# Expert weights requested in the order in which their buffers are freed, and routing placed a round earlier

### Which function is being tuned?

```python
scores = sigmoid(x @ router_w.T)
_, topk_idx = top_k(scores + e_bias[None, :], 4)
topk_w = take_along_axis(scores, topk_idx, axis=1)
topk_w = topk_w / (topk_w.sum(axis=-1, keepdims=True) + 1e-20)
combine = zeros((512, 16)).at[arange(512)[:, None], topk_idx].add(topk_w)

def step(acc, xs):
    gu_w, d_w, c = xs
    g, u = split(x @ gu_w.T, 2, axis=1)
    return acc + c[:, None] * (silu(g) * u @ d_w.T)
routed = scan(step, 0, (gate_up_proj, down_proj, combine.T))
shared = silu(x @ shared_gate_w.T) * (x @ shared_up_w.T) @ shared_down_w.T
out = x_before + routed + shared
```

### What does the change do?

Gate requests for block b+1 now stand ahead of the down requests for block b in SyncE's program; the first block's gates are requested before the loop, the last block's down part after it. The ranks product moves from TensorE's round 1 to round 0, the table of places from VectorE's round 2 to the end of round 0, and ScalarE splits all four gate pieces of the shared expert before the router's scores. The choice of experts marks the taken ones in one instruction each, and makes `chosen` once at the end. At the end each gather has a semaphore of its own. The helper functions allow shared tiles behind the blocks (`FIRST < TM`); with `FIRST = 4` and `TM = 4` there are none, and rounds and loads are numbered as before.

```diff
+FIRST = 4
+LOADS = BLOCKS + 1 + (FIRST < TM)
...
     def choose(dve):
         link = linker(dve)
-        link(nc.vector.memset(chosen[:], 0.0))
...
             link(nc.vector.tensor_tensor(mine, first[:], by_token(best), ALU.is_equal))
-            link(nc.vector.tensor_tensor(chosen[:], chosen[:], mine, ALU.add))
-            if j < TOP - 1:
-                link(nc.vector.tensor_scalar(first[:], mine, -3.0e38, None, ALU.mult))
-                link(nc.vector.tensor_tensor(left[:], left[:], first[:], ALU.add))
+            link(nc.vector.scalar_tensor_tensor(out=left[:], in0=mine, scalar=-3.0e38, in1=left[:], op0=ALU.mult, op1=ALU.add))
+        link(nc.vector.tensor_scalar(chosen[:], left[:], -1.0e38, None, ALU.is_lt))
...
+        def block_of(i):
+            return i - FIRST if FIRST <= i < FIRST + BLOCKS else None
...
         def load_of(i):
-            return max(0, i - TM + 1)
+            return min(max(0, i - FIRST + 1), BLOCKS + 1)
...
+        def begins_load(i):
+            return is_round(i) and i > 0 and load_of(i) != load_of(i - 1)
...
                 sp.wait_ge(r["table_ready"], 2)
-                with sp.Fori(0, BLOCKS) as b:
+                which = sp.value_load(r["expert"][0:1, 0:1], min_val=0, max_val=E - 1)
+                for q in range(GP):
+                    sp.wait_ge(lo_gu[q], 1)
+                    load_gu(q, which).then_inc(in_gu[q], 16)
+                with sp.Fori(0, BLOCKS - 1) as b:
+                    which = sp.value_load(r["expert"][0:1, bass.ds(b + 1, 1)], min_val=0, max_val=E - 1)
+                    skip = dict(cond=sp.value_load(r["fresh"][0:1, bass.ds(b + 1, 1)], min_val=0, max_val=1))
+                    for q in range(GP):
+                        sp.wait_ge(lo_gu[q], b + 2)
+                        load_gu(q, which).then_inc(in_gu[q], 16)
                     which = sp.value_load(r["expert"][0:1, bass.ds(b, 1)], min_val=0, max_val=E - 1)
                     skip = dict(cond=sp.value_load(r["fresh"][0:1, bass.ds(b, 1)], min_val=0, max_val=1))
-                    for q in range(GP):
-                        sp.wait_ge(lo_gu[q], b + 1)
-                        load_gu(q, which).then_inc(in_gu[q], 16)
                     for j in range(IK):
                         sp.wait_ge(lo_dn[j], b + 1)
                         load_dn(j, which).then_inc(in_dn[j], 16)
...
+                which = sp.value_load(r["expert"][0:1, BLOCKS - 1:BLOCKS], min_val=0, max_val=E - 1)
+                skip = dict(cond=sp.value_load(r["fresh"][0:1, BLOCKS - 1:BLOCKS], min_val=0, max_val=1))
+                for j in range(IK):
+                    sp.wait_ge(lo_dn[j], BLOCKS)
+                    load_dn(j, which).then_inc(in_dn[j], 16)
...
             @block.gpsimd
...
+                for q in range(GP):
+                    pool.wait_ge(lo_gu[q], LOADS)
+                for j in range(IK):
+                    pool.wait_ge(lo_dn[j], LOADS)
...
             @block.scalar
...
-                for q in range(2):
+                for q in range(GP):
                     split_gu(0, q)
                 r["copies"](act)
                 r["scores"](act)
-                for q in range(2, GP):
-                    split_gu(0, q)
...
             @block.vector
...
-                    if i == 2:
-                        r["places"](dve)
...
                         nc.vector.tensor_tensor(h_f[:], up[i % 2][:], silu[:], ALU.mult).then_inc(h_ready, 1)
+                    if i == 0:
+                        r["places"](dve)
...
                 for m in range(TM):
-                    dve.wait_ge(in_y[m], 16 * TOP)
                     for j in range(TOP):
                         n = TOP * m + j
+                        dve.wait_ge(in_y[n], 16)
...
             @block.tensor
...
-                    if i == 1:
+                    if i == 0:
                         r["ranks"](pe)
```

More of the change, by code:

```diff
@@ L1595 @@
 BLOCKS = TOK * TOP // P + E * (P - 1) // P
-LOADS = BLOCKS + 1
+FIRST = 4
+LOADS = BLOCKS + 1 + (FIRST < TM)
 ROUNDS = TM + BLOCKS
@@ L1819, in experts, with tile_of, tiles_until, is_round @@
         y_banked, y_shared, y_copied, x_done, stored = sem("y_banked"), sem("y_shared"), sem("y_copied"), sem("x_done"), sem("stored")
-        in_y = [sem(f"in_y{i}") for i in range(TM)]
+        in_y = [sem(f"in_y{i}") for i in range(TOP * TM)]
         x = keep["x"]
         r = router(nc, io, keep, ctx, y[0], y[1], x_bank)
+        def block_of(i):
+            return i - FIRST if FIRST <= i < FIRST + BLOCKS else None
+        def tile_of(i):
+            return i if i < FIRST else i - BLOCKS
         def load_of(i):
-            return max(0, i - TM + 1)
+            return min(max(0, i - FIRST + 1), BLOCKS + 1)
+        def tiles_until(i):
+            return min(i + 1, FIRST) + max(0, i + 1 - FIRST - BLOCKS)
+        def is_round(i):
+            return 0 <= i < ROUNDS
+        def begins_load(i):
+            return is_round(i) and i > 0 and load_of(i) != load_of(i - 1)
+        def ends_load(i):
+            return i == ROUNDS - 1 or load_of(i) != load_of(i + 1)
+        def banked_until(i):
+            return sum(1 for n in range(i + 1) if not ends_load(n))
         with nc.Block() as block:
@@ L1855, in _ @@
                         load_dn(j, which).then_inc(in_dn[j], 16)
+                skip = {}
+                if FIRST < TM:
+                    for q in range(GP):
+                        sp.wait_ge(lo_gu[q], BLOCKS + 1)
+                        load_gu(q, E).then_inc(in_gu[q], 16)
+                which = sp.value_load(r["expert"][0:1, BLOCKS - 1:BLOCKS], min_val=0, max_val=E - 1)
[3 more added lines that the diff above has]
+                    load_dn(j, which).then_inc(in_dn[j], 16)
+                skip = {}
+                if FIRST < TM:
+                    for j in range(IK):
+                        sp.wait_ge(lo_dn[j], BLOCKS + 1)
+                        load_dn(j, E).then_inc(in_dn[j], 16)
                 for m in range(TM):
@@ L1896, in _ @@
                         nc.gpsimd.indirect_dma_start(gathered[n % len(gathered)], None, keep["ys_dram"],
-                                                     bass.IndirectOffsetOnAxis(ap=r["place"][:, j * TM + m:j * TM + m + 1], axis=0)).then_inc(in_y[m], 16)
+                                                     bass.IndirectOffsetOnAxis(ap=r["place"][:, j * TM + m:j * TM + m + 1], axis=0)).then_inc(in_y[n], 16)
             @block.scalar
@@ L1912, in split_dn @@
                         else:
-                            act.wait_ge(y_banked, l + TM - 1)
+                            act.wait_ge(y_banked, l + FIRST - 1)
                     nc.scalar.activation(dn_hi[:, j, :], dn_raw[j], ACT.Copy).then_inc(hi_dn[j], 1)
@@ L1920, in copy_y @@
                 def copy_y(b):
-                    act.wait_ge(y_banked, TM + b + 1)
+                    act.wait_ge(y_banked, FIRST + b + 1)
                     if b >= 2:
@@ L1936, in _ @@
                 for i in range(ROUNDS + 2):
-                    if i - 2 >= TM:
-                        copy_y(i - 2 - TM)
-                    if TM <= i - 1 < ROUNDS:
+                    if i >= 2 and block_of(i - 2) is not None:
+                        copy_y(block_of(i - 2))
+                    if begins_load(i - 1):
                         for j in range(IK):
                             split_dn(load_of(i - 1), j)
-                    more = TM <= i + 1 < ROUNDS
-                    if more:
+                    more = block_of(i + 1) is not None
+                    if begins_load(i + 1):
                         split_gu(load_of(i + 1), 0)
                         split_gu(load_of(i + 1), 1)
-                        rows_high(i + 1 - TM, 0)
+                    if more:
+                        rows_high(block_of(i + 1), 0)
                     if 0 <= i - 1 < ROUNDS:
@@ L1949, in _ @@
                         nc.scalar.activation(ht_hi[:, :, :].rearrange("p k n -> p (k n)"), h_bank[:], ACT.Copy).then_inc(ht_hi_ready, 1)
-                    if more:
+                    if begins_load(i + 1):
                         split_gu(load_of(i + 1), 2)
                         split_gu(load_of(i + 1), 3)
-                        rows_high(i + 1 - TM, 1)
+                    if more:
+                        rows_high(block_of(i + 1), 1)
                     if i < ROUNDS:
-                        if i < TM - 1:
-                            act.wait_ge(gu_banked, i + 1)
+                        if not ends_load(i):
+                            act.wait_ge(gu_banked, banked_until(i))
                         else:
@@ L1978, in rows_low, with add_shared @@
                     nc.vector.tensor_tensor(bx_lo[:, cols], x_bank[:], bx_hi[:, cols].bitcast(F32), ALU.subtract).then_inc(x_lo, 1)
-                def add_shared(m):
-                    dve.wait_ge(y_banked, m + 1)
+                def add_shared(i):
+                    m = tile_of(i)
+                    dve.wait_ge(y_banked, i + 1)
```

(45 more changed lines are left out.)

### What does the profiler show before the change?

The page is one execution under the profiler, slowest core; times in us unless marked ns, Lnnn a source line. Parts: engine busy times, 40 slices in busy tenths (PEclk is TensorE's granted clock), DMA queues, the critical chain, the costliest instruction groups (busy, mean ns, idle before and its releaser), DMA issues. The chain is left out here.

```text
span 3112.6 us, 35218 instructions
## 1 busy us (share of the span) xinstructions
PE 2616.8 (84%) x13333; PEld 1793.4 (58%) x13333; DVE 1612.7 (52%) x1608; ACT 1476.6 (47%) x2201; POOL 269.8 (9%) x172
## 2 busy tenths in 40 slices
PE   6479999999997999999999997878767566566783
PEld 4357777777774444444444445655556565555672
DVE  4553323323323676776677675457445455455654
ACT  2232222222223878777877872256124444444552
POOL 0201221222212000000000000000020000000002
PEclk9779999999998999999999998989888887887886
DMA  3134444454445455533333331362043545544214
GB/s 142 63 129 148 150 156 155 151 163 151 158 147 195 135 195 187 166 120 121 118 119 119 112 95 61 115 156 54 25 191 123 198 171 185 204 158 166 75 48 155
DMA packets 187898, 426.58 MB, mean 137 GB/s; under 512 B 19408, under 2 KB 86608, under 8 KB 185168
## 3 DMA queue, kind: packets, MB, share of 16 engines
q1 hardware_dynamic: 173296, 374.64, 36.6%
q0 software_dynamic: 13536, 49.29, 4.3%
q10 hardware_dynamic: 912, 0.53, 0.1%
HBM read 341.04 MB, written 154.14 MB: 159 GB/s over the span
## 5 line engine op out<-in xcount | busy, mean ns | idle before, releaser
L905 ACT ACTIVATE a_e<-a_score,guard,rstd_all 128x512 f32<-128x512 f32 x1024 | 712.5, 777 | 201.4 <-PE a_score L990 201.4
L1004 PE MATMUL a_acc<-a_e,a_v_in 128*64 128x512 f32 x2048 | 495.4, 605 | 0.0
L990 PE MATMUL a_score<-a_q,a_k_in 64*128 64x512 f32 x3072 | 426.7, 410 | 17.7 <-DMA a_k_in<-k_scratch 17.7
L990 PEld LDWEIGHTS a_score<-a_q,a_k_in 64*128 64x128 f32 x3072 | 270.4, 185 | 271.2 <-ACT a_e L905 206.0
L635 ACT ACTIVATE sums<-c_kp,bias_k 128x512 fp32r<-128x512 f32 x128 | 88.1, 688 | 532.6 <-PE c_kp L767 532.6
L925 DVE TENSOR_TENSOR x_now<-x_now,a_e 128x2048 f32<-128x2048 f32 x120 | 274.6, 2290 | 121.9 <-ACT a_e L905 121.9
L925 DVE TENSOR_TENSOR a_e_more<-a_e_more,a_e 128x2048 f32<-128x2048 f32 x120 | 274.4, 2289 | 115.0 <-ACT a_e L905 114.9
L691 DVE SCALAR_TENSOR_TENSOR sums<-c_kp,bias_k,sums 128x512 fp32r<-128x512 f32 x128 | 96.1, 750 | 407.1 <-ACT x_now L638 407.1
L1004 PEld LDWEIGHTS a_acc<-a_e,a_v_in 128*64 128x64 f32 x2048 | 125.1, 136 | 239.3 <-issue 167.6
L2058 PE MATMUL f_x_bank<-identity,sums 128*128 128x128 f32 x248 | 50.5, 341 | 245.8 <-DVE f_bx_lo L1978 220.4
L611 POOL TENSOR_TENSOR rstd_all<-c_var,c_power 128x64 f32<-128x64 f32 x16 | 168.8, 10548 | 616.7 <-DVE c_var L714 616.7
(11 more groups left out here) (348 smaller groups left out, 4388.1 us busy)
## 6 DMA issues: line engine op xcount, KB each, us to landing
k_scratch<-sums SPq DMA_DIRECT2D x128, 512.0 KB, 2.7
a_k_in<-k_scratch SPq DMA_DIRECT2D x128, 512.0 KB, 3.4
q_t<-in_gate_up_dram SPq DMA_DIRECT2D x64, 768.0 KB, 5.4
w_raw_next<-in_gate_up_dram SPq DMA_DIRECT2D x64, 768.0 KB
w_raw_next<-in_down_dram SPq DMA_DIRECT2D x96, 512.0 KB
vc_scratch<-w_raw_next SPq DMA_DIRECT2D x64, 512.0 KB, 4.2
a_v_in<-vc_scratch SPq DMA_DIRECT2D x128, 256.0 KB, 2.7
c_raw<-in_ctx_t_dram SPq DMA_DIRECT2D x16, 1024.0 KB
```

What stands on the lines that cost most here:

```text
L905: nc.scalar.activation(e[:, b, j, i, :], score[j][t % BANKS][:], ACT.Exp, bias=keep["guard"][:, 2 * p + j, masked:masked + 1], scale=keep[ ...
L990: last = nc.tensor.matmul(score[j][t % BANKS][:], k_in[rows, b, kh, i * P:(i + 1) * P], q[rows, p % 2, part, :], start=(a == 0), stop=(a = ...
L1004: last = nc.tensor.matmul(acc[p % 2][rows, :], v_in[:, b, i, rows], e[:, g % 2, j, i, :], start=(chunk == 0 and i == 0), stop=(chunk == ST ...
```

### What were the times without the change?

| | before |
|---|---|
| median of 3 runs | 3113.57 us (3111.37 to 3115.3) |
| the profiled execution | 3114.36 us, span 3112.6 us |
| busy: PE, DVE, ACT, POOL | 2616.8, 1612.7, 1476.6, 269.8 us |
| granted TensorE clock, mean | 0.914 |
| expert stage | from about 2253 us to the end |
| waits of ACT's gate split for a gate load | 210.7 us |

### Faster or slower?

New time over old: 0.9084, so faster.

The changed kernel takes 2828.07 us (2827.19 to 2829.24, 4 runs) against 3113.51 us (3111.37 to 3115.3, 4 runs): ratio 0.9084, interval 0.9068 to 0.9099, 285 us saved. The predicted 2917 us (2890 to 2965) had the direction and the request order as its cause, but too small a gain. The profiled execution took 2827.53 us, its span is 2825.8 us, its mean granted clock 0.954 (0.914 before).

What follows compares the result with a forecast made beforehand. It took the block rounds as bound by a serial loop, not an engine. Savings of 179 us in the blocks, about 15 in routing and some 3 at the end, together 197, gave 2917 us, 8 in 10 between 2890 and 2965.

Steps and rivals of the forecast that it cites:

- the loop and its two waits: Block rounds: serial loop, TensorE busy 15.2 of about 20 us; gate split waits 7.75 us for loads, VectorE's gate part 3.8 us.
- A round so comes to 16.2 us: Block rounds: VectorE's gate part starts at 2908.4 instead of 2912.2, 3.8 us sooner in a 20.0 us round.
- 15.2 us of TensorE's busy time: Block rounds before the change: TensorE was read as busy 15.2 us in a round of about 20 us.
- 17 us for rounds with a new expert: Block rounds: 17 us where the expert changes (16 rounds), 16 us where it stays (15 rounds).
- 330 GB/s against a full rate of 360: Loads in block rounds: a changing round of 5.6 MB at 17 us wants 330 GB/s; about 360 come at full DMA share.
- 31 new rounds (512 us): Block rounds: 15 and 16 rounds at 16 and 17 us, 512 us where about 691 were spent, 179 us less.
- Routing: 15 predicted: Routing: ranks product a round earlier, so TensorE's 25 us wait for the first scattered rows shrinks by about 15 us.
- The end: 3 predicted: Kernel's end: sums taken up as each gather lands give some 3 us.

### Why was the prediction right in kind and too small?

**Main cause.** The gates of the next block were requested behind the down part of the current one in one in-order queue, though their buffers had been free for 10 us or more of a round of 20 (in one round the last gate piece was split by 2920.03 us, the first piece of the next only from 2930.66). The order of the requests alone, put into the kernel before, took it from 3115.05 to 2848.89 us, and the stretch of 30 blocks from 690.6 to 431.1; all else that the change holds, without it, took the kernel to 3091.1 us and left that stretch at 690.1. The old order cost three things in the block rounds:

- Landing of gate loads behind a new expert, with their traffic: 85 us. That is what the old kernel gained when every load after the first block's was left out (3029.68 us).
- Queue order where nothing is loaded: VectorE's first gate operation came 3.8 us after its last down operation, also in each round of the kernel without those loads, and comes at once now. Over the 29 rounds that have this wait it is about 110 us (the last of the 30 splits no next gates).
- TensorE's clock: in that wait TensorE stood, and the turning of rows and the down product behind it ran at the lower clock, 1.09 and 5.8 us instead of 0.63 and 4.15. Over 29 rounds that is about 61 us.

The three make 257 us of the 259.5 that the 30 blocks lost. Most of what is left of the 266 measured lies ahead of them: with the new order alone the blocks began 5.1 us sooner.

**Right: the loop and its two waits.** The prediction read the blocks as a serial loop with TensorE partly idle, priced the 3.8 us that even a skipped load leaves between down split and gate split, and named the wait for landing beside it. Both came out: with the loads left out the 3.8 us stayed, and the landing was worth 85 us.

**The step that failed: "A round so comes to 16.2 us".** It took 3.8 from 20.0 and left every other duration of the round as the old trace had it, among them a down product of 5.75 us. That duration was not a property of the product: it was the product at a lower clock, behind the very wait that the change removes. With 4.15 us for it the same subtraction gives 14.6 us; the measured round is 14.45 us. The old trace had the evidence: a stretch of the round in which TensorE worked without a gap (2923 to 2929 us) ran at granted clock 1.00, the down product behind the gap at 0.72, and the same 18 matmuls of the shared tiles took 4.12 us. In the windows of the kernel before (us, busy of PE, PEld, DVE, ACT, POOL, then clock, DMA share and GB/s):

```profile
2913.00:2917.00 4.00, 0.63 (x5) 0.66 (x6) 4.00 (x5) 4.00 (x5) 0.00 (x0) 1.00 0.00 0
2917.00:2923.00 6.00, 6.00 (x22) 4.79 (x21) 4.09 (x4) 1.24 (x4) 0.54 (x1) 0.72 0.27 90
2923.00:2929.00 6.00, 6.00 (x39) 5.97 (x38) 3.50 (x3) 3.70 (x5) 0.54 (x1) 1.00 0.22 89
```

The changed kernel with VectorE's down splits made twice (3008.8 us) shows cause and effect: 3.77 us of VectorE work added to a round made it 6.05 us longer, 2.27 of it TensorE's slower clock, at a granted clock of 0.57 behind the wait. The Trainium skill, "TensorE: Matmul & The Clock Gate", Part 1, says that the array's clock is gated by how busy TensorE has been, between 1.2 and 2.4 GHz. The trace agrees: 0.57 after the wait, 1.00 in the changed kernel's blocks, where that wait is gone.

The prediction's 15.2 us of TensorE's busy time in a round were also counted partly at the lower clock; now 13.9 us are busy in a round of 14.45 (249.91 of 260 us).

**A term that did not exist: 17 us for rounds with a new expert.** The prediction added a microsecond for loads in contention, and set 330 GB/s against a full rate of 360 (its 5.6 MB are 5632 KB of 1024 bytes, so 339 GB/s). Rounds of both kinds take 14.45 us, also where loads come at 348 GB/s on average with the DMA engines busy 0.91 of the time.

**A miscount.** The prediction set 31 new rounds (512 us) against a stretch of 691 us that held only 30; the last round stands in the chain behind another name. The miss of 81 us on the blocks (512 us for 431.1) is so one round of 16.5 us, 30 rounds that were 2.07 us too long, 62 us, and 2.4 us for the first and last of them, which took 13.7 and 12.8 us.

**Routing: 15 predicted, 25.3 measured** up to the end of the last shared tile. The prediction priced one thing, TensorE's shorter wait for the first scattered rows, and that term came out: 25.4 to 9.6 us, 15.8 less. What it left out is that TensorE came to that wait 9.3 us sooner (2307.5 us instead of 2316.8), 1.6 of it already at the start of the stage. The scatter starts 21.9 us earlier (2301.94 to 2280.04), more than one shared round of 13.7. In the old trace the ranks product stood behind the first tile's down product, and the choice behind two gate splits; both waits went, not one. The choice starts as soon as the scores exist (2265.67 instead of 2272.04) and takes 6.7 us instead of 7.9; the ranks are there when the first hidden product is made. Part of the 25.3 is the request order: with the old order put back the blocks began 19.4 us sooner. What each of the routing's moves is worth was not run apart.

**The end: 3 predicted, 2.0 measured,** from the last but one block's down product to the end of the span (54.2 to 52.2 us). That gain is not secure: with the old request order put back, the same end took 54.1 us.

### What carries over to other kernels?

Where one in-order queue serves several buffers, list the order in which the buffers come free and issue in that order; a request whose buffer is free late blocks all behind it, even when a condition skips the transfer. When a wait in a loop is removed, reprice the TensorE work behind it: look in the windows for the granted clock before and after the wait, and take the matmul's duration from a stretch that ran at full clock. Here the loop gained twice, the wait and the clock.

### What did the runs show of the hardware that was not expected?

- A wait of about 4 us per round costs 2.1 to 2.3 us more through the clock: 1.09 for 0.63 us on four transposes, 5.8 to 5.97 for 4.15 us on 18 matmuls. The first figure is from the rounds without a load in the old order, the second from VectorE's longer splits in the new one.
- Loads kept their pace beside the row traffic. In the changed kernel between 2380 and 2412 us, with three new experts in a row, the 40 equal slices of the DMA view moved, with a mean of 362 (GB/s):

```profile
GB/s 192 399 338 253 346 307 315 422 412 443 422 335 392 415 417 399 410 415 387 348 394 376 392 420 402 410 425 433 425 410 374 348 317 387 384 399 379 215 46 164
```

The prediction had taken about 360 GB/s as the full rate; slices of over 400 are common. The Trainium skill, "DMA: Bandwidth & Descriptors", Specifications, gives 435 GB/s as the ceiling of the fabric. The busiest slices here, 433 and 443, lie at it, the one a little below and the other 2% above.
